# Layer 1's key terms stored in another order and loaded in two steps, with a third expert among the rough products

### What does this kernel compute?

```python
xn = _layernorm(x)
q, k, v = to_heads(xn @ w_qkv)                # 16 heads of 8 channels
q, k = _apply_rope(q, cos, sin), _apply_rope(k, cos, sin)
att = softmax(where(causal, q @ k.T / sqrt(8), -inf))
attn = (att @ v).merged() @ w_out
gates = softmax(xn @ Wg + bg)                 # 8 experts, the best one is taken
h = gelu(xn @ W1 + b1, exact)
ffn = take(h @ W2 + b2, argmax(gates))
x = x + attn + ffn
```

### Which lines change?

`K_TERMS` becomes (part, first row, copies): each part of the keys is stored when it is made, to every second term. Before, part 0 was stored once, then parts 0 and 1, then all three. The terms of the queries are as before, so the pairs come in another order but are the same six. The stores of the first two parts count on one semaphore, those of the last on another. Group 0 is loaded by five terms of each of `QS` and `KS` after the first four stores, and by the last term of each after the last two stores; the other groups are loaded whole, as before. Expert 5 moves from ahead of the slots into slot 3, expert 6 from slot 5 to 8, expert 7 from 11 to 13, and the last expert's second product from slot 14 to 16.

```diff
@@ -40,7 +40,7 @@
 
 TERMS = 6
 Q_TERMS = ((0, 0, 3), (1, 3, 2), (2, 5, 1))
-K_TERMS = ((1, 5), (2, 3), (3, 0))
+K_TERMS = ((0, 1, 3), (1, 2, 2), (2, 0, 1))
 
 
 def key_widths():
@@ -77,8 +77,8 @@
     "glu_a": 8, "glu_b": 8, "down0_made": 8,
     "stats1": 4, "moments1": 4, "biased1": 1, "scales1": 1, "xn1_ready": 4, "x1T_made": 1, "x1T_copied": 1, "splits1": 2,
     "z1_made": 1, "route1": 8, "pick_turned": 1, "rope_in": 4, "rope": 10, "rope_cast": 4,
-    "q_parts_stored": 48, "k_parts_stored": 48,
-    "parts_loaded0": 64, "parts_loaded1": 32, "parts_loaded2": 32, "v1_filled": 3, "v1_made": 1, "v1_copied": 2, "rough1_made": NMJ * NG, "max1": NMJ * NG,
+    "parts_stored": 64, "last_parts_stored": 32,
+    "parts_loaded0": 96, "parts_loaded1": 32, "parts_loaded2": 32, "v1_filled": 3, "v1_made": 1, "v1_copied": 2, "rough1_made": NMJ * NG, "max1": NMJ * NG,
     "max1_parts": 3 * NG, "maxT1_made": NG, "maxT1_copied": NG, "max1_stored0": 8 * NG, "max1_stored1": 8 * NG, "max1_rows0": 8 * NG, "max1_rows1": 8 * NG,
     "scores1_made": NEJ * NG, "probs1_made": NEJ * NG, "probs1_masked": NEJ * NG,
     "values1_made": NT * NG, "pv1_copied": NG // 2, "o1_turned": NG // 2, "o1_ready": NG, "ocT_made": 1, "ocT_copied": 1,
@@ -101,9 +101,9 @@
 MAX_TURN = 1
 
 
-EXPERT_AT = {5: 6, 11: 7}
-
-LAST_DOWN = 14
+EXPERT_AT = {3: 5, 8: 6, 13: 7}
+
+LAST_DOWN = 16
 
 
 def maxima_slot(g):
@@ -512,24 +512,28 @@
                 load_rows0(up, 1)
 
                 for m, (part, first, n) in enumerate(Q_TERMS):
-                    parts, at = K_TERMS[m]
+                    kpart, at, copies = K_TERMS[m]
+                    stored = "parts_stored" if m < 2 else "last_parts_stored"
                     if m < 2:
                         sp.wait_ge(sem["rope_cast"], up("rope_cast", 2 * m + 1))
                     else:
                         sp.wait_ge(sem["rope"], up("rope", 9))
                     sp.dma_start(scratch[0, first:first + n].rearrange("m p t -> p m t"),
-                                 pq[:, 0, part:part + 1, :].broadcast_to([P, n, S])).then_inc(sem["q_parts_stored"], 16)
+                                 pq[:, 0, part:part + 1, :].broadcast_to([P, n, S])).then_inc(sem[stored], 16)
                     if m < 2:
                         sp.wait_ge(sem["rope_cast"], up("rope_cast", 2 * m + 2))
                     else:
                         sp.wait_ge(sem["rope"], up("rope", 10))
-                    sp.dma_start(scratch[1, at:at + parts].rearrange("m p t -> p m t"), pq[:, 1, 0:parts, :]).then_inc(sem["k_parts_stored"], 16)
+                    sp.dma_start(scratch[1, at:TERMS:2][0:copies].rearrange("m p t -> p m t"),
+                                 pq[:, 1, kpart:kpart + 1, :].broadcast_to([P, copies, S])).then_inc(sem[stored], 16)
+
+                def load_terms(j, first, last):
+                    sp.dma_start((QS, KS)[j][DH1 * first:DH1 * last, 0, :, :],
+                                 scratch[j, first:last].rearrange("m (d h) t -> (m d) h t", h=H)[:, 0:GH, :])\
+                        .then_inc(sem["parts_loaded0"], 16)
 
                 def load_group(g):
                     for j, dst in enumerate((QS, KS)):
-                        if g == 0:
-                            stored = ("q_parts_stored", "k_parts_stored")[j]
-                            sp.wait_ge(sem[stored], up(stored, PER[stored]))
                         sp.dma_start(dst[0:TERMS * DH1, g % LOADED, :, :],
                                      scratch[j].rearrange("m (d h) t -> (m d) h t", h=H)[:, GH * g:GH * (g + 1), :])\
                             .then_inc(sem[f"parts_loaded{g % LOADED}"], 16)
@@ -542,7 +546,13 @@
 
                 if b == 0:
                     sp.wait_ge(s_keys, 1)
-                for g in range(LOADED):
+                sp.wait_ge(sem["parts_stored"], up("parts_stored", 64))
+                load_terms(0, 0, TERMS - 1)
+                load_terms(1, 1, TERMS)
+                sp.wait_ge(sem["last_parts_stored"], up("last_parts_stored", 32))
+                load_terms(0, TERMS - 1, TERMS)
+                load_terms(1, 0, 1)
+                for g in range(1, LOADED):
                     load_group(g)
                 for g in range(NG):
                     rows_group(g)
@@ -922,7 +932,7 @@
                         unread_products(o, 24)
                     if m % NMJ == 0:
                         parts = f"parts_loaded{g % LOADED}"
-                        pe.wait_ge(sem[parts], up(parts, 32 * (g // LOADED + 1)))
+                        pe.wait_ge(sem[parts], up(parts, 32 * (g // LOADED + (2 if g % LOADED == 0 else 1))))
                     if t == 0:
                         pe.matmul(o, identb[:, :], mask1[:, :], start=True, stop=False, skip_group_check=True)
                     else:
```

### Where does the old version spend its time?

The page is one execution under the profiler, slowest core; times in us unless marked ns, Lnnn a source line. Parts: engine busy times, 40 slices in busy tenths (PEclk is TensorE's granted clock), DMA queues, the critical chain, the costliest instruction groups (busy, mean ns, idle before and its releaser), DMA issues.

```text
span 1130.5 us, 34936 instructions
## 1 busy us (share of the span) xinstructions
PE 1072.6 (95%) x14754; PEld 769.3 (68%) x14754; DVE 793.7 (70%) x1992; ACT 559.3 (49%) x1033; POOL 245.2 (22%) x537
## 2 busy tenths in 40 slices
PE   7899999999999999999999999999999999999998
PEld 6677747786477864778558775678746777477863
DVE  7778776677765776666867678667776678764673
ACT  4535465354643646445473455644466364643335
POOL 3121042111421113220241203401043110411113
PEclk8999999999999999999999999999999999999999
DMA  8000310012000120003100040100410003000220
GB/s 303 22 5 10 91 27 21 4 54 60 14 22 3 62 54 13 22 3 95 22 21 13 2 99 17 32 3 2 100 27 21 4 21 81 17 22 3 66 49 11
DMA packets 34846, 43.02 MB, mean 38 GB/s; under 512 B 3722, under 2 KB 29346, under 8 KB 34658
## 3 DMA queue, kind: packets, MB, share of 16 engines
q1 hardware_dynamic: 34692, 40.80, 13.3%
HBM read 25.58 MB, written 15.20 MB: 36 GB/s over the span
## 4 chain that ended last, share of the span: by engine, by line
PE 65%; DVE 13%; ACT 4%; DMA 4%; issue 3%; POOL 2%; SPq 1%; POOLq 0%; DVEq 0%; ACTq 0%
DVE mx L1638 9%; PE banks L585 7%; PE banks L569 7%; PE banks L961 6%; PE banks L571 6%; PE banks L570 6%; PE banks L945 4%; PE banks L732 4%; PE banks L773 3%; PE banks L801 3%; PE banks L933 3%; PE banks L578 3%; DMA KS<-scratch 2%; PE banks L829 2%; POOL big L1241 2%
## 5 line engine op out<-in xcount | busy, mean ns | idle before, releaser
L1638 DVE TENSOR_REDUCE mx<-banks 128x1 f32<-128x384 f32 (+3 forms) x352 | 204.6, 632 | 68.5 <-PE banks L933 67.2
L1181 ACT ACTIVATE big<-banks 128x512 f32<-128x512 f32 (+1 forms) x352 | 176.1, 560 | 104.0 <-PE banks L945 103.6
L1260 POOL TENSOR_SCALAR_AFFINE_SELECT big<-big 128x128 f32<-128x128 f32 (+2 forms) x352 | 123.6, 351 | 414.3 <-ACT big L1181 403.7
L1011 ACT ACTIVATE big<-banks 128x512 f32<-128x512 f32 x192 | 114.5, 598 | 136.2 <-PE banks L571 122.7
L1241 POOL TENSOR_SCALAR_AFFINE_SELECT big<-big 64x512 f32<-64x512 f32 x96 | 67.6, 705 | 293.3 <-ACT big L1098 283.1
L945 PE MATMUL banks<-QS,KS 98*128 98x256 bf16 (+3 forms) x512 | 113.3, 300 | 7.6 <-DMA QS<-mrows 4.9
L933 PE MATMUL banks<-KS,QS 96*128 96x384 bf16 (+3 forms) x512 | 117.0, 299 | 0.0
L1083 ACT ACTIVATE act<-banks 128x512 f32<-128x512 f32 x64 | 38.4, 600 | 133.1 <-PE banks L571 133.1
L961 PE MATMUL banks<-big 128*32 128x512 f32 (+3 forms) x1024 | 95.5, 445 | 8.4 <-POOL big L1260 8.1
L1155 ACT ACTIVATE act<-banks,small 128x512 f32<-128x512 f32 x64 | 43.9, 686 | 88.6 <-PE banks L571 88.6
L1499 DVE SCALAR_TENSOR_TENSOR x<-banks,rt,x 128x128 f32<-128x128 f32 x256 | 71.9, 344 | 10.2 <-PE banks L732 8.7
(11 more groups left out here) (233 smaller groups left out, 2140.8 us busy)
## 6 DMA issues: line engine op xcount, KB each, us to landing
scratch<-big SPq DMA_DIRECT2D x16, 384.0 KB, 3.0
QS<-scratch SPq DMA_DIRECT2D x32, 192.0 KB, 3.9
KS<-scratch SPq DMA_DIRECT2D x32, 192.0 KB, 4.7
scratch<-big SPq DMA_DIRECT2D x16, 256.0 KB, 2.4
xin<-in_x SPq DMA_DIRECT2D x8, 256.0 KB, 2.8
x<-in_x SPq DMA_DIRECT2D x8, 256.0 KB, 3.1
scratch<-big SPq DMA_DIRECT2D x16, 128.0 KB, 2.3
out<-hn SPq DMA_DIRECT2D x8, 256.0 KB, 2.4
```

The costliest lines, as they stand in the source:

```text
L1011: scalar.activation(dst, src, ACT.Copy).then_inc(sem[done], 1)
L1181: scalar.activation(ring[:, m % RING, 0:w * k], bank(b, ("scores1", m))[:, 0:w * k], ACT.Exp)\
L1260: pool.affine_select(out=block_, in_=block_, compare_op=ALU.is_ge, fill=0.0, base=0, pattern=[[0, k], [1, P]], channel_multiplier=-1).then ...
L1638: dve.reduce_max(mx1[:, 0, t, h0:h0 + k], bank(b, ("rough1", slot))[:, 0:w * k].rearrange("p (h k) -> p h k", h=k), AX)\
```

### How fast was the old version?

| what | value |
|---|---|
| time, median of 3 runs | 1132.27 us (1131.09 to 1133.28) |
| the profiled execution: its time, its span | 1132.61 us, 1130.5 us |
| TensorE matmul (PE) busy | 1072.6 us, 95% |
| VectorE (DVE) busy | 793.7 us, 70% |
| ScalarE (ACT) busy | 559.3 us, 49% |
| GpSimd (POOL) busy | 245.2 us, 22% |
| mean DMA rate | 38 GB/s |
| DVE maxima of rough products, L1638 | 352 of 632 ns, idle ahead of them 68.5 us, 67.2 of it for PE L933 |
| chain that ended last | PE 65%, DVE 13%, ACT 4%, DMA 4%, issue 3% |
| largest lines of the chain | DVE L1638 9%, PE L585 7%, PE L569 7%; DMA KS<-scratch 2% |

### What did the forecast say?

It took TensorE, then the stack's last store and load, then VectorE as limits; 8 sequences x 1.9 us = 15 us, less about 3 us taken back by later waits, left 12 us: 1120 us, between 1114 and 1129 us.

### What happened to the run time?

Change in run time: +2.4%.

The changed kernel takes 1158.89 us (median of 4 runs, 1157.85 to 1160.92) against 1132.73 us of the kernel before on the same chip: 1.0236 times as long, 95% interval 1.0218 to 1.0254. It is slower by 26 us, and the forecast was 1120 us.

The account below looks back on a forecast made before the run.

Parts of the forecast that it names:

- The expert's 1.8 us goes into slots where VectorE limits; it should just be covered: In the slots: three products stand ahead of the moved expert, a maximum takes about 0.6 us, so its 1.8 us costs nothing.
- Expert 7 no longer fills the wait ahead of the transposed maxima, but expert 6 and 5 together do: Ahead of the transposed maxima: experts 5 and 6 fill TensorE's wait in place of expert 7; no size given.
- The first product starts 1.5 to 2.2 us earlier: At each sequence's first rough product: one expert less ahead and a sooner stack start it earlier, with VectorE following at once.
- Five terms travel while the last parts are stored: In the keys' store and load: smaller last store and load save an estimated 2 us of the chain's 8.3 us, some lost.
- The way to the other side: Displaced experts hold up products, maxima's rows or exponentials by 2.2 us a sequence, loads land no sooner: 1135 us; slower 0.05.

### Why was the prediction wrong?

The main cause of the 26 us is the move of the experts: with it alone the kernel took 1148.86 us (ratio 1.0134), with the stores and loads alone 1136.22 us (1.0046), with both 1158.89 us (1.0236). What both cost beyond the sum of the two, 3 us by the medians and 6 us by the ratios with an uncertainty of about 5, goes with longer waits and three falls of TensorE's clock in the place of two.

**"The expert's 1.8 us goes into slots where VectorE limits; it should just be covered": the step that failed.** The prediction saw VectorE busy for 4.9 of 5 us and took TensorE to have room. But TensorE's lead over VectorE is short: four products of queries and keys stand ahead of expert 5 (not three, as was said), and their maxima take 2.35 us, while TensorE was back with the fifth only after 2.96 us (from 261.06 to 264.02 us). In the kernel before, expert 6 stood behind six products and found 2.21 us of maxima not yet taken (262.34 to 264.55 us); VectorE had the seventh at 264.56. Expert 5 behind four found 1.7 us (262.2 to 263.9 us). Between two experts stand five products; with one expert they take TensorE 3.03 us (264.02 to 267.05), and their maxima take 2.68 us. So VectorE stood still for 0.5 and 0.4 us in every sequence at the full clock, and for up to 3.01 us behind expert 5 where the clock had fallen. A busy share of 98% was that of an order in which TensorE was just fast enough. From the first product of queries and keys to the first with the values a sequence took 18.57 us in the place of 16.49 at the full clock, which is 16.3 us more in the eight: more than the whole expert, 14.4 us.

**"Expert 7 no longer fills the wait ahead of the transposed maxima, but expert 6 and 5 together do": wrong.** TensorE waited there for 1.38 us in the place of 0.41, and expert 7, behind it, made VectorE wait for 1.02 us. With expert 7 put back into slot 11 and the last product into slot 14 (and the loads of before) both were gone and the kernel took 1141.23 us, where the experts' move alone had taken 1148.86.

**"The first product starts 1.5 to 2.2 us earlier": wrong, it started later.** From the projection of the values to that product a sequence took 14.9 us in the place of 14.4 (119.5 and 115.3 us for eight), although TensorE had 1.8 us less to do. Expert 5 had hidden the transfer of the keys: of its 14.4 us only 3.3 came back when it was moved alone. The wait of at most 0.86 us that the prediction read was what was left over beside expert 5, and it should have been read as: where TensorE waits already, taking expert 5 away wins nothing, for the load sets the start. With the experts moved alone, the four sequences in which it had waited before changed by -0.1 to +0.4 us and the other four gained 0.7 to 1.3 us, and the waits were up to 2.67 us.

**"Five terms travel while the last parts are stored", 2 us saved of the chain: hardly, and nothing saved.** On average over the sequences, counted from the first product of the values' projection, the last store landed at 9.67 us in the place of 10.05: with a third of the bytes it still took 2.94 us in the place of 3.14. The last load then took 4.50 us in the place of 3.68, and the keys were there 0.8 us later, at 14.53 us. In a sequence with a long wait the fourth store landed at 395.10 us, and the first step was issued at 395.11, later than the queries' load in the kernel before (394.16). A key store that grew from 128 to 384 KB now goes ahead of it; what that store alone costs was not measured. And 0.7 us behind the first step the second one was issued anyway. The cut then made the load slower: the 384 KB of queries and keys took 5.9 us in steps of 40 and 8 rows (395.11 to 401.05), 4.4 us as a whole (395.72 to 400.15, in the kernel that loads it so). With the cut at 32 and 16 rows the last load took 3.42 us in the place of 4.88, and the kernel 1149.61 us. The Trainium skill, page DMA: Bandwidth & Descriptors, section on why a DMA increments its semaphore by 16, says that such a load runs on the largest number of engines up to 16 that divides its outermost sizes. By it, 40 rows use 10 engines and 8 rows use 8, while 48, 32 and 16 rows use all 16; as an estimate from that page, the busiest engine then carries 40 KB of group 0 in the place of 24 KB. The runs agree, slow with 40 and 8, fast with 48 and with 32 and 16, and so do the semaphores' increments by the DMA side in the traces: 16 for each load of 48, 32 or 16 rows, and 40 for the four loads of 40, 40, 8 and 8, which is 10 + 10 + 8 + 8 and one more a load.

**The clock was not in the sum.** In three sequences TensorE stood still for 3.63, 3.65 and 3.87 us, and its granted clock fell from 1.00 to 0.50 for up to 6.8 us; the first products and expert 5 came in that time. With 24 products that nobody reads put ahead of the wait the clock stayed at 1.00, the way from the first product of queries and keys to the first with the values was 6.9 us shorter in total, and the kernel took 1151.43 us.

**The way to the other side** was named by its mechanism, displaced experts that hold up products and loads that don't land sooner, but priced at 1135 us: 2.2 us a sequence was right for the slots alone (2.05), and it took for granted that expert 5's own 1.8 us would be won ahead of them.

### What carries over to other kernels?

Before work is moved out of a stretch, ask what it hides there: where a wait stands behind it already, even one of 0.2 to 0.9 us, moving the work wins nothing, and where none does, it wins no more than the load was ahead. Before it is moved into a stretch where another engine looks full, count how far that engine is behind at the very slot: work of 1.8 us, and some 0.4 us from a product's start to its maxima, needs 2.2 us of maxima not yet taken there. Here 2.21 us just did and 1.7 us did not. A slot just ahead of a wait that is already in the order is better still: expert 7 put back there, with the last product, made the kernel faster by some 7 us. When a load is cut in steps, cut it so that each step's outermost size stays a multiple of 16, as 32 and 16 rows did here, and compare the landing of the last step with that of the whole load.

### What did the runs show that was not expected?

- The smallest load was not the fastest: 32 KB in 8 rows took 4.88 us, behind 320 KB in 40 rows, where 64 KB in 16 rows took 3.42 us behind 256 KB in 32 rows.
- The clock's fall doesn't follow from the length of the last wait alone. It fell after waits of 3.63, 3.65 and 3.87 us, in other kernels after waits of 2.16 to 2.67 us and once of 1.74 us, and it stayed at 1.00 after 2.46, 2.20, 2.08 and 2.04 us. The Trainium skill, page TensorE: Matmul & The Clock Gate, section on what is actually happening, has the lower clock as the default which activity lifts; the traces here show just its two levels, 0.50 and 1.00.
- Products that nobody reads, 1.5 us of them in a wait that is there anyway, made the changed kernel faster by about 7 us (1158.89 to 1151.43 us, ratios to the kernel before of 1.0236 and 1.0162).
